# A row of w built by a VectorE block transpose instead of a TensorE product with ones

**Trace summary.** How to read it: one execution, slowest core, us unless ns; L and a number is a source line. 1 busy time by engine, 2 the same in 40 slices (tenths; PEclk the granted TensorE clock), 3 DMA queues, 4 the chain that set the end, 5 groups by cost and what they waited for, 6 DMA issues and landing times.

```text
span 523.7 us, 10806 instructions
## 1 busy us (share of the span) xinstructions
PE 497.8 (95%) x3486; PEld 437.9 (84%) x3486; DVE 426.6 (81%) x1134; ACT 325.4 (62%) x841; POOL 204.7 (39%) x110
## 2 busy tenths in 40 slices
PE   2899899999999999999999997999999999999995
PEld 2578688787878887787888776989999999999995
DVE  4876977887787788778777548599999999999995
ACT  1457366556646655664665454477888888887860
POOL 3101552464265346426533545333341624334230
PEclk9999999999999999999999998699999999999998
DMA  7632022022102202220000000117253452725335
GB/s 248 162 104 81 1 82 80 2 81 82 48 33 80 80 3 77 80 69 12 1 1 1 1 15 22 35 21 218 72 153 110 110 152 69 216 71 153 111 111 151
DMA packets 52804, 41.88 MB, mean 80 GB/s; under 512 B 12146, under 2 KB 46526, under 8 KB 52766
## 3 DMA queue, kind: packets, MB, share of 16 engines
q1 hardware_dynamic: 52780, 41.57, 27.8%
HBM read 24.63 MB, written 17.05 MB: 80 GB/s over the span
## 4 chain that ended last, share of the span: by engine, by line
PE 85%; DVE 7%; issue 2%; DMA 2%; ACT 1%; SPq 1%; POOL 1%; DVEq 0%; POOLq 0%
PE bank L956 19%; PE bank L1061 11%; PE bank L1063 10%; PE bank L1062 9%; PE bank L939 9%; PE bank L1024 6%; PE bank L888 5%; PE bank L991 5%; PE bank L1001 3%; PE bank L1015 3%; PE bank L901 2%; PE bank L980 1%; PE bank L984 1%; DVE yT L862 1%; DVE band L690 1%
## 5 line engine op out<-in xcount | busy, mean ns | idle before, releaser
L505 ACT ACTIVATE band<-bank,edge 128x192 f32<-128x192 f32 x488 | 154.1, 531 | 40.3 <-PE bank L1063 31.4
L1061 PE MATMUL bank<-yT,band 128*128 (+1 forms) x512 | 106.6, 291 | 4.5 <-POOL yT L467 3.4
L467 POOL TENSOR_TENSOR yT<-yT,soft_room 128x2048 f32 (+3 forms) x18 | 67.5, 3751 | 109.9 <-DMA soft_room<-shift_rows 109.1
L1063 PE MATMUL bank<-yT,band 128*128 (+1 forms) x512 | 101.0, 280 | 0.0
L1062 PE MATMUL bank<-yT,band 128*128 (+1 forms) x512 | 97.7, 273 | 0.0
L423 POOL TENSOR_TENSOR band<-yT 128x2048 f32 (+1 forms) x14 | 50.4, 3600 | 116.4 <-ACT yT L518 116.4
L956 PE MATMUL bank<-nt_room,band 128*128 128x256 f32 x352 | 84.6, 380 | 0.5 <-ACT yT L518 0.5
L1061 PEld LDWEIGHTS bank<-yT,band 128*128 128x128 f32 x512 | 79.6, 196 | 6.5 <-issue 5.2
L1062 PEld LDWEIGHTS bank<-yT,band 128*128 128x128 f32 x512 | 79.9, 197 | 0.0
L1063 PEld LDWEIGHTS bank<-yT,band 128*128 128x128 f32 x512 | 79.8, 197 | 0.0
L862 DVE TENSOR_TENSOR yT<-yT,weights 128x512 f32 x64 | 74.8, 1170 | 0.0
(11 more groups left out here) (115 smaller groups left out, 727.1 us busy)
## 6 DMA issues: line engine op xcount, KB each, us to landing
out<-yT SPq DMA_DIRECT2D x15, 1024.0 KB, 5.8
yT<-in_x SPq DMA_DIRECT2D x10, 1024.0 KB, 5.5
band<-in_x SPq DMA_DIRECT2D x5, 1024.0 KB, 5.5
weights<-table_rows SPq DMA_DIRECT2D x16, 256.0 KB, 3.5
soft_room<-shift_rows SPq DMA_DIRECT2D x16, 128.0 KB, 6.2
band<-in_x SPq DMA_DIRECT2D x2, 512.0 KB, 4.5
out<-yT SPq DMA_DIRECT2D x2, 512.0 KB, 3.8
taps<-book_wide SPq DMA_DIRECT2D x12, 24.5 KB
```

Source lines behind the costliest of these rows:

```text
L467: return pool.tensor_tensor(own, own, shifts[:, u, chans, images].rearrange("p c b -> p b c").unsqueeze(3) .to_broadcast([P, images.stop - ...
L505: ins = nc.scalar.activation(dst, src, ACT.Copy, scale=keep)
L1061: T.matmul(dst[:, c, :, :], band[:, par, CB + ch, :], src, start=True, stop=False)
L1063: ins = T.matmul(dst[:, c, :, 0:HG - 1], band[:, par, ch, :], src[:, :, 1:HG], start=False, stop=True)
```

**Timings so far.**

- time, median of 3 runs: 524.68 us (523.31 to 525.08)
- time of the profiled execution: 525.85 us
- its span: 523.7 us
- PE busy (matmul): 497.8 us, 95%
- PE weight loads: 437.9 us, 84%
- DVE busy: 426.6 us, 81%
- ACT busy: 325.4 us, 62%
- POOL (GpSimd) busy: 204.7 us, 39%
- chain that ended last, share of PE: 85%

**Reference program.**

```python
# block 1
v = group_norm(x)
p = einsum('oc,bchw->bohw', W_qkv, v) + b_qkv        # [16, 256, 1024]
ph = p.reshape(b, 8, 32, 1024)                       # heads of 32 channels
att = softmax(einsum('bhdn,bhen->bhde', ph, ph) * 1024 ** -0.5)
x = x + W_proj @ (att @ ph) + b_proj
# block 2
x = x + depthwise_conv_7x7(group_norm(x)) + bias
```

**Patch.** The diagonal matrix, the product with ones and the copy of its result are taken out. DVE transposes the column w, repeated 32 times, in blocks of 32 x 32, so that each partition gets the 32 numbers w of its own head for each half (`w_rows`, 128 x 64). The bias is written only inside the four heads of each half, by four operations on 32 partitions each, into a tensor whose remaining parts hold -1e30 from a load at the start. The sum `aw` is made by four products of 32 partitions and one reduction over 128 x 64 instead of two products with reduction over 128 x 128. The factor N moves from the row to the bias, and the factor 1 / N leaves `beta`. The columns of the next image wait for an earlier semaphore. The -1e30 mask is loaded for both halves (128 x 256 instead of 128 x 128).

```diff
-STAT_LINKS, PARTS_LINKS, MIX_LINKS, SOFT_LINKS, TABLE_LINKS = 11, 4, 1, 3, 9
+STAT_LINKS, PARTS_LINKS, MIX_LINKS, SOFT_LINKS, TABLE_LINKS = 11, 4, 1, 4, 9
...
             return room[:, image * CH * N:image * CH * N + n]
 
         taps = sb("taps", [PARTS * TAPS, SLOTS, C], BF16)
-        ident, mask, ones = sb("ident", [P, P]), sb("mask", [P, P]), sb("ones", [P, P])
+        ident, ones = sb("ident", [P, P]), sb("ones", [P, P])
 
         squares = sb("squares", [P, 4, C // CH // 32, CH, B])
 
...
         scaled = [nt_room[:, i, :].rearrange("p (b c h) -> p b c h", b=B, h=HG) for i in range(2)]
         soft_room = sb("soft_room", [P, 2, C])
         att = halves(soft_room[:, 0, :])
-        w_bc = soft_room[:, 1, :]
+        w_rows, w_att = (soft_room[:, 1, i * CH * HEAD:(i + 1) * CH * HEAD].rearrange("p (h e) -> p h e", h=CH) for i in range(2))
         shifts = soft_room[:, :, :].rearrange("p u (c b) -> p u c b", b=B)
-        diag = sb("diag", [P, CH, P])
+        bias = sb("bias", [P, CH, P])
 
         bn = sb("bn", [P, CH, 2, 6])
         stat, stat_t, back, back_t = (sb(n, [P, 2, 32]) for n in ("stat", "stat_t", "back", "back_t"))
...
                 sp.dma_start(xraw[0][:, h, :], x_v[:, h, 0, :]).then_inc(first_loaded[h], 16)
             sp.dma_start(book_turns, book.rearrange("n o -> o n").to_broadcast([PERM_COPIES, BOOK])).then_inc(book_turned, 16)
             for dst, src in ((ident[:, :], ident_d), (wqT_sb, wqT.rearrange("(h p) c -> p h c", p=P)),
-                             (mask[:, :], mask_d), (bq_sb, bq), (bp_sb, bp), (cb_sb, cbias),
+                             (bias[:, :, :], mask_d.unsqueeze(1).to_broadcast([P, CH, P])), (bq_sb, bq), (bp_sb, bp), (cb_sb, cbias),
                              (edge[:, :], edge_d),
                              (wpT_sb, wpT.rearrange("(h p) c -> p h c", p=P)),
                              (wq_sb, wq.rearrange("(h p) c -> p h c", p=P))):
...
                         copy_out(j)
                     return
 
-                def diagonal():
-
-                    act.wait_ge(w_ready, i + 1)
-                    for h in range(CH):
-                        ins = nc.scalar.activation(diag[:, h, :], ident[:, :], ACT.Copy, scale=wcol[:, h:h + 1])
-                    ins.then_inc(diag_ready, 1)
-
-                if stage_b:
-                    diagonal()
                 for h in range(CH):
                     act.wait_ge(gram_done, i * 2 + h + 1)
 
                     nc.scalar.activation(z_sb[:, h, :], GRAM[h][:, C:2 * C], ACT.Copy, scale=SPLIT ** -2).then_inc(hl_out, 1)
-                if not stage_b:
-                    diagonal()
                 copy_out(0)
-                act.wait_ge(wbc_done, i + 1)
-                nc.scalar.activation(w_bc, CW[:, C:2 * C], ACT.Copy, scale=float(N)).then_inc(w_out, 1)
                 copy_out(1)
                 act.wait_ge(u_done, i + 1)
                 nc.scalar.activation(u_sb, UX[:, :].rearrange("p (h c) -> p h c", h=CH), ACT.Copy).then_inc(u_out, 1)
...
 
                 dve.wait_ge(cols_done, i + 1)
                 if not stage_a:
-                    V.scalar_tensor_tensor(beta[:, :, :], CW[:, 0:CH * B].rearrange("p (h b) -> p h b", h=CH), 1.0 / N,
-                                           mean_bp[:, :, :], ALU.mult, ALU.add).then_inc(beta_ready, 1)
+                    V.tensor_tensor(beta[:, :, :], CW[:, 0:CH * B].rearrange("p (h b) -> p h b", h=CH), mean_bp[:, :, :],
+                                    ALU.add).then_inc(beta_ready, 1)
                 if stage_a:
                     mix.start(i)
                     mix.link(small_sum(w0, 0))
                     mix.end()
                     V.tensor_tensor(wcol, w0, bq_sb, ALU.add).then_inc(w_ready, 1)
+                    dve.wait_ge(w_ready, i + 1)
+                    V.transpose(w_rows, wcol.unsqueeze(2).to_broadcast([P, CH, HEAD])).then_inc(rows_ready, 1)
                 if only(i, B):
                     second_means()
                     band_some(0, 0, 1, 3)
...
                     whole_gram()
                 if stage_a:
 
-                    dve.wait_ge(w_out, i + 1)
+                    dve.wait_ge(rows_ready, i + 1)
                     soft.start(i)
-                    for h in range(CH):
-                        ins = V.scalar_tensor_tensor(diag[:, h, :], w_bc[:, h * P:(h + 1) * P], wcol[:, h:h + 1],
-                                                     mask[:, :], ALU.mult, ALU.add)
-                    ins.then_inc(wbc_out, 1)
+                    for p0 in range(0, P, HEAD):
+                        own = slice(p0, p0 + HEAD)
+                        ins = V.scalar_tensor_tensor(bias[own, :, own], w_rows[own, :, :], float(N),
+                                                     wcol[own, :].unsqueeze(2).to_broadcast([HEAD, CH, HEAD]), ALU.mult, ALU.mult)
+                    ins.then_inc(bias_ready, 1)
                 if more:
                     image_norm(i + 1, nxt)
                 if not only(i, 0, 1, B):
                     sum_squares(i - 2)
                 if stage_a:
                     dve.wait_ge(s_done, i + 1)
-                    dve.wait_ge(wbc_out, i + 1)
-                    soft.link(V.tensor_tensor(att, SN[:, 0:C].rearrange("p (h e) -> p h e", h=CH), diag[:, :, :], ALU.add))
+                    dve.wait_ge(bias_ready, i + 1)
+                    soft.link(V.tensor_tensor(att, SN[:, 0:C].rearrange("p (h e) -> p h e", h=CH), bias[:, :, :], ALU.add))
                     soft.link(V.tensor_reduce(smax, att, AX.X, ALU.max))
                     V.tensor_scalar(nmax, smax, -SCALE, None, ALU.mult).then_inc(nmax_ready, 1)
                     dve.wait_ge(exp_done, i * 2 + 2)
...
                     dve.wait_ge(att_ready, i + 1)
                     if stage_b:
                         dve.wait_ge(aw_kept, i)
-                    for h in range(CH):
-                        ins = V.tensor_tensor_reduce(diag[:, h, :], att[:, h, :], w_bc[:, h * P:(h + 1) * P], 1.0, 0.0,
-                                                     ALU.mult, ALU.add, aw[:, h:h + 1])
-                    ins.then_inc(aw_ready, 1)
+                    for p0 in range(0, P, HEAD):
+                        own = slice(p0, p0 + HEAD)
+                        ins = V.tensor_tensor(w_att[own, :, :], att[own, :, own], w_rows[own, :, :], ALU.mult)
+                    soft.link(ins)
+                    V.tensor_reduce(aw, w_att, AX.X, ALU.add).then_inc(aw_ready, 1)
                     soft.end()
                 if more:
                     split_lo(i + 1, 2)
...
                 def columns():
 
                     if stage_b:
-                        pe.wait_ge(wbc_out, i)
+                        pe.wait_ge(w_ready, i)
                     if stage_a:
                         if only(i, 0):
                             pe.wait_ge(wq_ready, 1)
...
                         ins = T.transpose(GB[:, m * C + k * P:m * C + (k + 1) * P], z_sb[:, k, m * P:(m + 1) * P], ident[:, :])
                 ins.then_inc(zt_done, 1)
 
-                pe.wait_ge(diag_ready, i + 1)
-                T.matmul(CW[:, C:2 * C], ones[:, :], diag[:, :, :].rearrange("p h c -> p (h c)"), start=True, stop=True)\
-                    .then_inc(wbc_done, 1)
                 x1(1)
 
                 pe.wait_ge(gram_out, i + 1)
...
```

More of the change, by code:

```diff
@@ L249, in build @@
         gram_done, hl_out, z_out = sem("gram_done"), sem("hl_out"), sem("z_out")
-        zt_done, gram_out, w_ready, w_out = sem("zt_done"), sem("gram_out"), sem("w_ready"), sem("w_out")
-        cols_done, diag_ready, wbc_done, wbc_out = sem("cols_done"), sem("diag_ready"), sem("wbc_done"), sem("wbc_out")
+        zt_done, gram_out = sem("zt_done"), sem("gram_out")
+        w_ready, rows_ready, bias_ready = sem("w_ready"), sem("rows_ready"), sem("bias_ready")
+        cols_done = sem("cols_done")
         u_done, u_out, s_done = sem("u_done"), sem("u_out"), sem("s_done")
```

**Estimate beforehand.** The prediction took TensorE to bound the image steps: 524.7 - 6.5 (product of ones) + 1.5 (VectorE shift) + 0.2 (mask load) = 519.9 us. It forecast 519.6 us, 517.6 to 522.8 us in 8 of 10 cases.

**Effect.** Slower: a run takes 7.5% more time than it did.

The changed kernel takes 563.86 us (median of four runs, 563.49 to 566.85) against 524.88 us before (523.31 to 525.53): slower by a ratio of 1.0755, 95% interval 1.0731 to 1.0779. The forecast was 519.6 us.

A forecast was written before the change was run, and what follows sets the result against it.

The forecast's parts named there:

- TensorE bounds the image steps: In the sixteen image steps, the chain of waits stays on TensorE from image to image, one step taking 18.24 us.
- the product of ones: TensorE's product of ones with the diagonal: 0.43 us per image, removed from fifteen images, gives 6.5 us.
- the transpose: VectorE's new 128x64 transpose, early in the step: 0.25 us, put at 0.3 us with the wait for its column.
- a loss of 0.1 us per image: VectorE later and TensorE earlier at the Gram merge, with 0.35 us of room: 1.5 us lost in all.
- small operations that cost about the same: On VectorE, bias (two of 343 ns) and sum (two of 285 ns) become four and five small operations, expected to overlap.
- VectorE's idle time: The 0.69 us in which VectorE waits for the logits, said to take up the rest of the bias and sum exchange.
- bad case: Bias 4 x 0.34 us, VectorE 1.0 us later at softmax, 0.1 us net loss per image, 526.5 us; slower had 0.06.

**Why the prediction was wrong.**

The prediction was faster by about 1%, and the kernel became slower by 7.5%, 563.9 us against 524.9 us. The main cause: of the four small VectorE products that form the sum `aw` and read both their operands from SBUF, one in each image but the first begins while GpSimd is squaring the previous image, and it stands still until the square ends, about 3.5 us for an operation of 0.2 us. With the row of w moved to PSUM, so that the products read only one operand from SBUF, the kernel took 517.6 us, and the longest of the products 0.23 us.

Point by point:

- It said that TensorE bounds the image steps, and that the product of ones is 0.43 us of its chain in each. This was right for the kernel before. With GpSimd's squares cut to one channel in both kernels, a step fell from 18.23 us before the change to 17.83 us after it, and the whole kernel from 522.7 to 514.8 us. With the squares in full, TensorE waits for VectorE in each step of the changed kernel from 40 to 320 us.
- It put the transpose at 0.25 us, 0.3 us with its wait, with a loss of 0.1 us per image, since the merge of the Gram matrix comes later. The size was right, 0.245 us. The loss was not there: with the row of w and `w0`, the first operand of the column sum, both in PSUM, TensorE waited for no engine from 40 to 280 us, and the kernel took 516.8 us.
- It exchanged the bias and the sum for small operations that cost about the same, the rest being taken up by VectorE's idle time. For the bias this was nearly right: four of 214 ns, 0.86 us in place of 0.61 us, and VectorE's idle time took it up. For the sum this is the step that failed. Unhindered, the four products take 0.90 us and the reduction 0.22 us, against 0.50 us for the two products with reduction; that much was still hidden. In the changed kernel the products took 61.5 / 15 = 4.1 us per image. VectorE could hide a part; 2.55 us per step reached TensorE: with `w0` alone in PSUM, so that only the products could be held, a step took 20.39 us, against 17.84 us with the row of w there too.
- Its bad case had the small operations as dear as large ones, which gave 526.5 us. This named the right engine and the wrong reason: the price was not in the operations but in who was running beside them. So the worst case was missed by 37 us. By the case's own terms, 1.0 us later with 0.69 us of room, the loss is 0.3 us per image and not the 0.1 us it used, which would be about 529.5 us.
- Its sum comes to 519.9 us, while the forecast itself says 519.6 us; the 0.3 us between them have no term.

The prediction had asked what the new operations cost and how much slack VectorE had, but not what GpSimd does at that moment. The trace of the kernel before held the answer. The two products with reduction, which the change took out, ran there from 161.46 to 161.96 us, and GpSimd's square began at 161.94 us:

```profile
161.46 0.28 DVE L808 CUSTOM_DVE_ANT_0 diag<-soft_room 128x128 f32<-128x128 f32 x1
...
161.67 0.29 DVE L808 CUSTOM_DVE_ANT_0 diag<-soft_room 128x128 f32<-128x128 f32 x1
...
161.94 3.60 POOL L423 TENSOR_TENSOR band<-yT 128x2048 f32 x1 [8.31 <-ACT yT L518]
```

The second had begun before the square. There were 0.5 us to the start of the square, and the new four products, one behind the other, need 0.9 us. Holds were also there to be read. In the third image of the kernel before, the column sum w0 + bq:

```profile
54.46 3.48 POOL L414 TENSOR_TENSOR band<-band 128x1024 f32<-128x1024 f32 x2
54.52 2.31 DVE L732 TENSOR_TENSOR columns_room<-columns_room 128x2 f32<-128x2 f32 x1
```

On 128x2 numbers it took 2.31 us in place of 0.16 us, begun 0.06 us after a fold of GpSimd. And in twelve of the sixteen images, the one from 150 us on among them, an operation of the group norm:

```profile
149.83 1.79 POOL L414 TENSOR_TENSOR band<-band 128x512 f32<-128x512 f32 x2
...
151.25 0.40 DVE L611 SCALAR_TENSOR_TENSOR dev<-columns_room,stat_t 128x32 f32<-128x32 f32 x1
```

This too reads two tensors from SBUF. It began during the last fold and ended with it, 151.65 and 151.62 us; with GpSimd's squares and folds cut to one channel it took 0.19 us in each image step. TensorE did not wait for it: a step takes 18.23 to 18.24 us with the hold and without it.

In the image that the kernel before shows at 165 us, the column sum began at 165.58 us, between the end of the square at 165.54 us and the start of the folds at 165.62 us. The held product moved it out of that gap: in 13 of the 16 images of the changed kernel it took about 1.02 us, 0.86 us over the 0.16 us that it needs. With `w0` alone in PSUM a step was 21.24 - 20.39 = 0.85 us shorter, and the kernel 563.9 - 553.1 = 10.8 us.

The differences per step, from one kernel measured to the next: -0.40 us for the product of ones, +2.55 us for the held product, +0.85 us for the held column sum, together +3.00 us, which is 21.24 - 18.24 us. Eleven of the fifteen steps are longer by about that much.

The Trainium skill has this in "SBUF — State Buffer", section "Who interferes with whom": a VectorE instruction with two SBUF inputs contends with a GpSimd instruction that reads SBUF, and whoever issues second is blocked in full. By this rule the fourth product should end with the square; the traces agree, with an end at 184.20 us and at 184.10 us.

**What to carry to other kernels.**

Before moving work to VectorE, look at what GpSimd runs in that stretch, and count for each new operation whether both tensors come from SBUF; such an operation beside a long GpSimd operation can cost the rest of that operation, 3.5 us here for 0.2 us of work. One operand in PSUM took the hold away (563.9 to 517.6 us); letting GpSimd's square start only after the sum `aw`, by one more wait, gave most of it back too (529.4 us, still 0.8% over the kernel before) but moved the hold to another operation. In a profile such a hold stands as length of the VectorE instruction, not as idle time, so look for instructions of one form of which some take far longer than the shortest. Here the products ranged from 203 to 3,606 ns and the column sum from 160 to 1,026 ns; its median, 1,020 ns, would have shown nothing, as most of its instructions were held.

**What the runs showed of the hardware that was not expected.**

- The order of the starts decided, as far as these traces show. A product that began at 180.43 us, 0.03 us before GpSimd's square, ran its usual 0.22 us across that start; the next, begun 0.20 us after it, took 3.54 us.
- Operations that read one tensor from SBUF were not held. Products with the second operand in PSUM took at most 0.228 us across the same square, and the bn_stats operations of the changed kernel, three in 1.84 us from 187.88 us on, kept their mean of 0.67 us though the folds of GpSimd ran until 184.19 + 4.22 = 188.41 us.
- Not every GpSimd operation held what ran beside it. The four bias operations read two SBUF tensors as well, and ran at 0.90 us in all from 171.97 us on, beside GpSimd's power of 128x4, which the profile shows from 171.54 us for 1.02 us. The Trainium skill, "SBUF — State Buffer", section "SBUF: two separate sides", has the first to start hold the shared ports for its whole instruction. By that rule they would stand still until 172.56 us; here they did not, and which part of that small operation's 1.02 us holds, if any, was not tried.
